# The first bytes of a two-layer adapter kernel in three transfers instead of two

## The chip, the cores and the metric

One core of one Trainium2 chip. The metric is the device time of one execution of the program, in microseconds, given as the median of several runs. The time of an execution is a little longer than the span of its instructions in the profile.

## The reference

Two conditional layers in float32, each added to its input. x has 8 x 128 = 1024 tokens of 512 features; there are 8 experts of rank 16.

```python
# layer 0: base product plus gated low-rank experts
base   = einsum('btd,od->bto', x, W)
logits = einsum('btd,ed->bte', x, Wr) + 5.0 * one_hot(expert of the sequence)
gates  = softmax over the top 2 of 8 logits, 0 elsewhere
h      = einsum('btd,erd->bter', x, A)
x      = x + base + 2.0 * einsum('bter,bte,eor->bto', h, gates, B)
# layer 1: a weight that is put together from eight integer tables
W1 = weight + sum_i scale_i * wscale_i * wq_i + scale . wzp
b1 = bias   + sum_i scale_i * bscale_i * bq_i + scale . wzp
x  = x + x @ W1.T + b1
```

## The kernel before

Features lie on the 128 partitions. The 512 features make four row blocks k (KC = 4), the 1024 tokens two halves h of 512, and a half has four token tiles of 128 (TPH = 4). The sum "x + ..." is folded into the weights by adding the identity to W0 and W1.

The products with W0 and W1 are split for accuracy: every operand v becomes v_hi (a cast by ScalarE or VectorE) and v_lo = v - v_hi (VectorE or GpSimd), and TensorE adds three products, hi*hi, hi*lo and lo*hi, in one accumulation bank. The low-rank h and the logits are one product of x with the table of A and Wr (136 columns, AG = 136), in plain float32; one call of `expert(n, k)` multiplies token tile n by the table of row block k and shows in the profile as two passes, each with a weight load (PEld) and a matmul (PE) of 136 columns, all with the line of `expert`, L550.

Each engine runs its own list in the order in which it is written, and waits for semaphores. The places that matter here:

- SyncE (`@block.sync`) issues all loads, one after the other, and later the stores. The tile `xwf` holds, by columns, the table of row block 0 (136), x of half 0 and row block 0 (512), W0 of row block 0 (512), and then the other row blocks. The first two transfers cut this row: `x0k0_t` is its first FIRST columns, `w0k0_t` the rest up to the end of W0's row block 0. The third is `x1k0_t`, x of the second half, row block 0; then come the other blocks of x and W0 (`xw_t`), the tables, and the weights of layer 1. The profile leaves out numbers in names: `x0k_t` is x0k0_t, `w0k_t` is w0k0_t, `x1k_t` is x1k0_t.
- TensorE (`@block.tensor`) begins with six matmuls of ones (L572). Then it waits for the first transfer and runs expert(0..3, 0), with a wait for the second transfer ahead of the third of them, and then `by_products(0, ...)`: four products w0_hi * act_hi (L584), four w0_hi * act_lo (L588), four w0_lo * act_hi (L592). After that come two products of the other half (L527 to L529) and the next row blocks in the same way.
- ScalarE casts x of row block 0 to act_hi in two pieces (L319, L321), the second with the semaphore `x_hi`; then W0's first 128 columns (L331) and x of the second half (L291).
- VectorE waits for the second transfer, casts W0's columns 128 to 511 (L470, semaphore `w0_first_hi`), adds the identity to the first 128 (L472), and forms act_lo (L382, `x_lo`) and w0_lo (L386, `w0_lo_s`).

Of the kernel before, what the change touches and what calls it, by code (L numbers as in the profile page):

```python
# [5 lines left out]
P = 128  # L6
BATCH = 8
SEQ = 128
D = 512
# [11 lines left out]
TPH = TILES // HALVES  # L21
ER = E * R
AG = ER + E
# [4 lines left out]
WQ_SLOTS = 6  # L28
SF = 3 * NW + KC
WARM = 6  # L30
FIRST = AG + D // 2


def cond_resid_kernel(nc, x0k0_t, w0k0_t, x1k0_t, xw_t, x1_t, agbe_t, w1_t, wq_t, small_t, out_t):
    fp32 = mybir.dt.float32
    f32r = mybir.dt.float32r
    bf16 = mybir.dt.bfloat16
# [7 lines left out]
    with ctx:  # L45
        def sb(name, shape, dt=fp32):
            return ctx.enter_context(nc.sbuf_tensor(name, shape, dt))

        def sem(name):
            return ctx.enter_context(nc.semaphore(name))  # L50
# [3 lines left out]
        xwf = sb("xwf", [P, AG + KC * 2 * D])  # L54
# [5 lines left out]
        act_hi = sb("act_hi", [P, 3, KC, TH], f32r)  # L60
# [58 lines left out]

        w0k0_in = sem("w0k0_in")  # L120
        x0k0_in = sem("x0k0_in")
        xw_in = [sem(f"xw_in{k}") for k in range(KC)]
        agbe_in = sem("agbe_in")
        x1k0_in = sem("x1k0_in")
# [8 lines left out]
        x_hi = sem("x_hi")  # L133
# [45 lines left out]
        def x_of(h, k):  # L179
            return xw[:, k, 1 if k else 0, :] if h == 0 else x1[:, k, :]  # L180
# [5 lines left out]
        def w0_of(k):  # L186
            return xw[:, k, 0 if k else 1, :]
# [6 lines left out]
        @block.sync  # L194
        def _(sp):
            def load_wq(j):
                if j >= WQ_SLOTS:

                    for k in range(2):
                        sp.wait_ge(dw[k], 2 * (j - WQ_SLOTS + 1))  # L200
                if j == 0:

                    for i in range(2):
                        sp.dma_start(wq[:, 0, i, :], wq_t[0, :, i, :]).then_inc(wq_first_in[i], 16)
                    return
                sp.dma_start(wq[:, j % WQ_SLOTS, :, :], wq_t[j]).then_inc(wq_in[j], 16)


            sp.dma_start(xwf[:, 0:FIRST], x0k0_t).then_inc(x0k0_in, 16)  # L209
            sp.dma_start(xwf[:, FIRST:AG + 2 * D], w0k0_t).then_inc(w0k0_in, 16)  # L210
            sp.dma_start(x1[:, 0, :], x1k0_t).then_inc(x1k0_in, 16)
            for k in range(1, KC):
                sp.dma_start(xw[:, k, :, :], xw_t[k - 1]).then_inc(xw_in[k], 16)
            sp.dma_start(agbe[:, :], agbe_t).then_inc(agbe_in, 16)
            sp.dma_start(small[:, :], small_t).then_inc(small_in, 16)
            sp.dma_start(x1[:, 1, :], x1_t[:, 0:D]).then_inc(x1_in[0], 16)
            sp.dma_start(x1[:, 2:KC, :], x1_t[:, D:]).then_inc(x1_in[1], 16)
            for q in range(PAIRS):
                sp.dma_start(w1[:, q, :], w1_t[q]).then_inc(w1_in[q], 16)
                for j in range(q * QUADS, (q + 1) * QUADS):  # L220
                    load_wq(j)
            for n, (h, o, c) in enumerate(OUT_PIECES):
                if n < len(OUT_PIECES) - 1:
                    sp.wait_ge(out_s, n + 1)
                else:
                    sp.wait_ge(last_out_s, 1)
                sp.dma_start(out_t[h, o, :, c], xw[:, o, h, c]).then_inc(out_stored, 16)
            sp.wait_ge(out_stored, 16 * len(OUT_PIECES))
# [57 lines left out]
        @block.scalar  # L286
        def _(act):
            nc.scalar.activation(tab[:, :], ones[:, 0:1], ACT.Sigmoid)

            def split_x(h, k):  # L290
                nc.scalar.copy(act_hi[:, h, k, :], x_of(h, k)).then_inc(x_hi, 1)  # L291

            def add_shift(q):
                act.wait_ge(w1_in[q], 16)
                nc.scalar.activation(w1[:, q, :], w1[:, q, :], ACT.Identity,  # L295
                                     bias=shift).then_inc(w1_shifted, 1)

            def evacuate(g):
                a, b = H_GROUPS[g]
                act.wait_ge(tile_mm, g + 1)  # L300
                nc.scalar.copy(hx[:, a:b, :].rearrange("p t c -> p (t c)"),  # L301
                               bank[H_GROUP_BANK[g]][:, 0:(b - a) * AG]).then_inc(hx_out, 1)

            def split_hgT(h):
                act.wait_ge(hgT_mm, h + 1)
                nc.scalar.copy(hgT_hi[:, h, :], bank[T_BANK][:, :]).then_inc(hgT_hi_s, 1)

            def split_y(n):
                h, m = n // KC, n % KC
                act.wait_ge(l0_mm, n + 1)  # L310
                nc.scalar.copy(act_hi[:, Y_SLOT[h], m, :], bank[L0_BANK[h][m]][:, :]).then_inc(y_hi, 1)  # L311

            def split_w1(k):
                act.wait_ge(dw[k], NW)
                nc.scalar.copy(w1_hi[:, k // 2, (k % 2) * D:(k % 2 + 1) * D],  # L315
                               w1[:, k // 2, (k % 2) * D:(k % 2 + 1) * D]).then_inc(w1_hi_s, 1)

            act.wait_ge(x0k0_in, 16)
            nc.scalar.copy(act_hi[:, 0, 0, 0:D // 2], x_of(0, 0)[:, 0:D // 2])  # L319
            act.wait_ge(w0k0_in, 16)  # L320
            nc.scalar.copy(act_hi[:, 0, 0, D // 2:D], x_of(0, 0)[:, D // 2:D]).then_inc(x_hi, 1)  # L321
            for k in range(KC):
                if k:
                    act.wait_ge(xw_in[k], 16)
                    split_x(0, k)
                    act.wait_ge(w0_diag, k)
                else:
                    act.wait_ge(w0_diag0, 1)

                c = slice(k * P, (k + 1) * P) if k < 2 else slice(0, D)  # L330
                nc.scalar.copy(w0_hi[:, k, c], w0_of(k)[:, c]).then_inc(w0_hi_s, 1)  # L331
                if k == 0:
                    act.wait_ge(x1k0_in, 16)
                    split_x(1, 0)
            act.wait_ge(agbe_in, 16)
            act.wait_ge(small_in, 16)
            nc.scalar.copy(sif[:, :], si[:, :]).then_inc(sif_s, 1)
            nc.scalar.copy(be_hi[:, :], be).then_inc(be_hi_s, 1)
            for k in range(1, KC):
                act.wait_ge(x1_in[k // 2], 16)  # L340
                split_x(1, k)
            act.wait_ge(shift_s, 1)
            add_shift(0)
            for g in range(len(H_GROUPS)):
                evacuate(g)
            act.wait_ge(gap_s, 1)
            for j, sign in ((0, -1.0), (1, 1.0)):
                nc.scalar.activation(wts[:, :, j], gap[:, :], ACT.Sigmoid, scale=sign).then_inc(wts_s, 1)
            add_shift(1)
            split_hgT(0)  # L350
            split_y(0)
            split_w1(0)
            split_y(1)
            split_w1(1)
            split_y(2)
            split_y(3)
            split_hgT(1)
            for n in range(KC, 2 * KC):
                split_y(n)
            split_w1(2)  # L360
            split_w1(3)
            act.wait_ge(b1_s, 1)

            for n, (h, o, c) in enumerate(OUT_PIECES[:-1]):
                act.wait_ge(l1_mm, n + 1)
                b = L1_BANK[h][o] if n < LAST_PIECE else LAST_BANK[n - LAST_PIECE]
                nc.scalar.activation(xw[:, o, h, c], bank[b][:, 0:c.stop - c.start], ACT.Identity,  # L367
                                     bias=b1[:, o:o + 1]).then_inc(out_s, 1)
# [156 lines left out]
        def _(pe):  # L525
# [19 lines left out]
            def expert(n, k):  # L545
                h, c = n // TPH, (n % TPH) * P
                g = [a <= n < b for a, b in H_GROUPS].index(True)
                a, b = H_GROUPS[g]

                return nc.tensor.matmul(bank[H_GROUP_BANK[g]][:, (n - a) * AG:(n - a + 1) * AG],  # L550
                                        x_of(h, k)[:, c:c + P], ag_of(k),
                                        start=k == 0 and n == a, stop=k == KC - 1 and n == b - 1)
# [42 lines left out]

            pe.wait_ge(x0k0_in, 16)
            for n in range(TPH):
                if n == TPH // 2:
                    pe.wait_ge(w0k0_in, 16)
                expert(n, 0)  # L600
            by_products(0, (1, 2, 3, 0))

# [120 lines left out]
```

## Time and profile before

| | us |
|---|---|
| median of 3 runs | 67.6 |
| lowest, highest | 67.01, 68.47 |
| the profiled execution | 67.1 |
| its span | 65.3 |
| TensorE matmul busy | 61.7 (95%) |
| VectorE, ScalarE, GpSimd busy | 44.6, 25.7, 11.1 |

Busy times are averages over the whole span; what a microsecond at one place is worth is read from the chain of work that ended last and from the timeline of that place.

### The profile page before, as it was taken

To read this page: it belongs to the slowest core of one execution; us is meant where nothing else is said; L and a number is where in the kernel's file an instruction comes from. 1 tells how busy PE (TensorE), PEld (TensorE's weight loads), DVE (VectorE), ACT (ScalarE), POOL (GpSimd) and SP (SyncE) were. 2 spreads that over 40 slices of the span, in tenths; PEclk is the share of its full clock that TensorE was granted. 3 is DMA by queue.
4 is the path that set the end of the run, shared out by engine and by line. 5 is a ranking of instruction groups with operands and counts; after the bars stand their busy time and mean duration, and the time that the engine had idled before them with its cause. 6 is when DMAs were issued, how large, how long until landed. Compare 5 with 4: busy or idle time off the path is not lost.

```text
span 65.3 us, 891 instructions
## 1 busy us (share of the span) xinstructions
PE 61.7 (95%) x306; PEld 51.3 (79%) x306; DVE 44.6 (68%) x97; ACT 25.7 (39%) x46; POOL 11.1 (17%) x26
## 2 busy tenths in 40 slices
PE   5999999999999999999999999999999999999930
PEld 2279888889999888888888888888888888888920
DVE  0029899997979499999999999999999400000020
ACT  5446459876113210810099238200011306944700
POOL 5000352798400000000029305000000000000000
PEclk9999999999999999999999999999999999999999
DMA  0899999999999999999991000000000000794462
GB/s 0 230 351 310 371 407 402 426 399 444 426 431 421 421 404 439 426 426 416 437 421 65 0 0 10 0 0 0 0 0 0 0 0 0 266 375 162 163 238 80
DMA packets 4323, 15.30 MB, mean 234 GB/s; under 512 B 608, under 2 KB 992, under 8 KB 3424
## 3 DMA queue, kind: packets, MB, share of 16 engines
q1 hardware_dynamic: 4320, 15.26, 59.6%
q8 instruction: 2, 0.03, 0.2%
q14 instruction: 1, 0.01, 0.0%
HBM read 13.16 MB, written 2.10 MB: 234 GB/s over the span
## 4 chain that ended last, share of the span: by engine, by line
PE 89%; DMA 5%; DVE 1%; SPq 1%; issue 0%; DVEq 0%
PE bank L529 21%; PE bank L527 21%; PE bank L528 21%; PE bank L550 12%; DMA xwf<-w0k_t 5%; PE bank L584 4%; PE bank L592 4%; PE bank L588 4%; PE bank L563 1%; DVE xwf L521 1%; SPq L209 1%; DVEq L520 0%
## 5 line engine op out<-in xcount | busy, mean ns | idle before, releaser
L414 DVE SCALAR_TENSOR_TENSOR w<-wq,wcoef,w 128x512 f32<-128x512 int32 x32 | 21.8, 746 | 0.4 <-DMA wq<-wq_t 0.3
L527 PE MATMUL bank<-act_hi,w_hi 128*128 128x512 f32 (+1 forms) x56 | 21.2, 379 | 0.0
L529 PE MATMUL bank<-act_hi,w_lo 128*128 128x512 f32 (+1 forms) x56 | 21.0, 375 | 0.0
L528 PE MATMUL bank<-act_lo,w_hi 128*128 128x512 f32 (+1 forms) x56 | 20.9, 374 | 0.0
L529 PEld LDWEIGHTS bank<-act_hi,w_lo 128*128 128x128 f32 x56 | 10.5, 188 | 1.9
L528 PEld LDWEIGHTS bank<-act_lo,w_hi 128*128 128x128 f32 x56 | 10.6, 188 | 1.8
L527 PEld LDWEIGHTS bank<-act_hi,w_hi 128*128 128x128 f32 x56 | 10.6, 188 | 1.8
L521 DVE TENSOR_SCALAR xwf<-bank,b 128x256 f32<-128x256 f32 x1 | 0.5, 484 | 10.6 <-PE bank L529 10.6
L311 ACT CAST act_hi<-bank 128x512 fp32r<-128x512 f32 x8 | 4.6, 593 | 7.4 <-PE bank L529 7.2
L367 ACT ACTIVATE xwf<-bank,b 128x512 f32<-128x512 f32 (+1 forms) x8 | 5.2, 663 | 5.1 <-PE bank L529 5.1
L315 ACT CAST w_hi<-w 128x512 fp32r<-128x512 f32 x4 | 2.5, 623 | 8.8 <-DVE w L414 8.8
L276 POOL TENSOR_TENSOR w_lo<-w,w_hi 128x512 fp32r<-128x512 f32 x2 | 2.6, 1342 | 16.7 <-ACT w_hi L315 16.7
L460 DVE TENSOR_TENSOR act_lo<-bank,act_hi 128x512 fp32r<-128x512 f32 x8 | 5.3, 687 | 0.1
L584 PE MATMUL bank<-act_hi,w_hi 128*128 128x512 f32 x12 | 3.5, 415 | 0.0
L470 DVE CAST w_hi<-xwf 128x384 fp32r<-128x384 f32 x1 | 0.4, 360 | 4.6 <-DMA xwf<-w0k_t 4.6
L572 PE MATMUL bank<-const-bfloat16-1.0 128*128 128x512 bf16 x6 | 2.7, 626 | 0.8 <-PEq L712 0.8
L301 ACT COPY hx<-bank 128x408 f32<-128x408 f32 (+1 forms) x3 | 1.4, 462 | 5.2 <-PE bank L550 5.2
L550 PE MATMUL bank<-agbe,x 128*128 128x136 f32 x24 | 3.4, 279 | 0.0
L295 ACT ACTIVATE w<-w,slen 128x1024 f32<-128x1024 f32 x2 | 2.3, 1153 | 2.5 <-DMA w<-w_t 2.4
L592 PE MATMUL bank<-act_hi,w_lo 128*128 128x512 f32 x12 | 3.2, 390 | 0.0
L588 PE MATMUL bank<-act_lo,w_hi 128*128 128x512 f32 x12 | 3.2, 390 | 0.0
L529 PE MATMUL bank<-hgT_hi,be_lo 128*128 128x512 f32 x8 | 3.1, 390 | 0.0
(67 smaller groups left out, 74.8 us busy)
## 6 DMA issues: line engine op xcount, KB each, us to landing
wq<-wq_t SPq DMA_DIRECT2D x7, 1024.0 KB, 14.5
out_t<-xwf SPq DMA_DIRECT2D x7, 256.0 KB, 2.1
xwf<-xw_t SPq DMA_DIRECT2D x3, 512.0 KB, 6.3
w<-w_t SPq DMA_DIRECT2D x2, 512.0 KB, 12.8
wq<-wq_t SPq DMA_DIRECT2D x2, 512.0 KB, 9.5
x<-x_t SPq DMA_DIRECT2D x1, 512.0 KB, 8.1
agbe<-agbe_t SPq DMA_DIRECT2D x1, 460.0 KB, 7.8
xwf<-w0k_t SPq DMA_DIRECT2D x1, 384.0 KB, 3.4
```

The source lines that it names most:

```text
L311: nc.scalar.copy(act_hi[:, Y_SLOT[h], m, :], bank[L0_BANK[h][m]][:, :]).then_inc(y_hi, 1)
L367: nc.scalar.activation(xw[:, o, h, c], bank[b][:, 0:c.stop - c.start], ACT.Identity, bias=b1[:, o:o + 1]).then_inc(out_s, 1)
L414: nc.vector.scalar_tensor_tensor(w1[:, q, c], wq[:, j % WQ_SLOTS, i % 2, c], wcoef[:, i:i + 1], w1[:, q, c], ALU.mult, ALU.add).then_inc(d ...
L460: nc.vector.tensor_tensor(act_lo[:, Y_SLOT[h], m, :], bank[L0_BANK[h][m]][:, :], act_hi[:, Y_SLOT[h], m, :].bitcast(fp32), ALU.subtract).t ...
L527: nc.tensor.matmul(dst, w_hi, a_hi, start=first, stop=False)
L528: nc.tensor.matmul(dst, w_hi, a_lo, start=False, stop=False)
L529: return nc.tensor.matmul(dst, w_lo, a_hi, start=False, stop=last)
L550: return nc.tensor.matmul(bank[H_GROUP_BANK[g]][:, (n - a) * AG:(n - a + 1) * AG], x_of(h, k)[:, c:c + P], ag_of(k), start=k == 0 and n == ...
L572: nc.tensor.matmul(bank[T_BANK][:, :], ones[:, 0:P], ones, start=True, stop=True)
L584: nc.tensor.matmul(bank[L0_BANK[0][m]][:, :], w0_hi[:, k, m * P:(m + 1) * P], act_hi[:, 0, k, :], start=k == 0, stop=False)
L588: nc.tensor.matmul(bank[L0_BANK[0][m]][:, :], w0_hi[:, k, m * P:(m + 1) * P], act_lo[:, 0, k, :], start=False, stop=False)
L592: nc.tensor.matmul(bank[L0_BANK[0][m]][:, :], w0_lo[:, k, m * P:(m + 1) * P], act_hi[:, 0, k, :], start=False, stop=False)
```

## The change

The row of the first bytes is cut in three places instead of two. The first transfer ends after the table and one token tile of x (FIRST = 136 + 128 columns instead of 136 + 256), a new second one brings the other three token tiles (384 columns), and the third W0's rows alone (512 columns instead of 768). TensorE runs one expert product, not two, ahead of its second wait, and that wait is for the new transfer. ScalarE casts 128 and then 384 columns of x, the second piece behind the new transfer. VectorE's code is the same; its wait is for the third transfer, with W0.

```diff
-FIRST = AG + D // 2
+FIRST = AG + P
...
+        x0k0_rest_in = sem("x0k0_rest_in")
...
             sp.dma_start(xwf[:, 0:FIRST], x0k0_t).then_inc(x0k0_in, 16)
-            sp.dma_start(xwf[:, FIRST:AG + 2 * D], w0k0_t).then_inc(w0k0_in, 16)
+            sp.dma_start(xwf[:, FIRST:AG + D], x0k0_rest_t).then_inc(x0k0_rest_in, 16)
+            sp.dma_start(xwf[:, AG + D:AG + 2 * D], w0k0_t).then_inc(w0k0_in, 16)
             sp.dma_start(x1[:, 0, :], x1k0_t).then_inc(x1k0_in, 16)
...
             act.wait_ge(x0k0_in, 16)
-            nc.scalar.copy(act_hi[:, 0, 0, 0:D // 2], x_of(0, 0)[:, 0:D // 2])
-            act.wait_ge(w0k0_in, 16)
-            nc.scalar.copy(act_hi[:, 0, 0, D // 2:D], x_of(0, 0)[:, D // 2:D]).then_inc(x_hi, 1)
+            nc.scalar.copy(act_hi[:, 0, 0, 0:P], x_of(0, 0)[:, 0:P])
+            act.wait_ge(x0k0_rest_in, 16)
+            nc.scalar.copy(act_hi[:, 0, 0, P:D], x_of(0, 0)[:, P:D]).then_inc(x_hi, 1)
...
             pe.wait_ge(x0k0_in, 16)
             for n in range(TPH):
-                if n == TPH // 2:
-                    pe.wait_ge(w0k0_in, 16)
+                if n == 1:
+                    pe.wait_ge(x0k0_rest_in, 16)
                 expert(n, 0)
             by_products(0, (1, 2, 3, 0))
...
         "x0k0_t": first[:, :FIRST],
-        "w0k0_t": first[:, FIRST:],
+        "x0k0_rest_t": first[:, FIRST:AG + D],
+        "w0k0_t": first[:, AG + D:],
```

On TensorE, at the start of its list, before the change (a row is one instruction or several alike, with the semaphores it waits for; each L550 row is one expert):

```order
L572 MATMUL bank<-const-bfloat16-1.0 128x512 x6
L550 MATMUL bank<-xwf 128x136 [waits x0k0_in]
L550 MATMUL bank<-xwf 128x136
L550 MATMUL bank<-xwf 128x136 [waits w0k0_in]
L550 MATMUL bank<-xwf 128x136
L584 MATMUL bank<-act_hi,w_hi 128x512 [waits w0_first_hi,x_hi]
```

The same place on TensorE after the change:

```order
L574 MATMUL bank<-const-bfloat16-1.0 128x512 x6
L552 MATMUL bank<-xwf 128x136 [waits x0k0_in]
L552 MATMUL bank<-xwf 128x136 [waits x0k0_rest_in]
L552 MATMUL bank<-xwf 128x136 x2
L586 MATMUL bank<-act_hi,w_hi 128x512 [waits w0_first_hi,x_hi]
```

The wait moves from the third expert to the second, and is for the new transfer; W0's own transfer is now waited for only through w0_first_hi.

On SyncE, at the start of the load list, before the change:

```order
L209 DMA xwf<-x0k_t 128x392
L210 DMA xwf<-w0k_t 128x768
L211 DMA x<-x1k_t 128x512
L213 DMA xwf<-xw_t 128x1024 x3
L214 DMA agbe<-agbe_t 128x920
```

The same place on SyncE after the change:

```order
L210 DMA xwf<-x0k_t 128x264
L211 DMA xwf<-x0k_rest_t 128x384
L212 DMA xwf<-w0k_t 128x512
L213 DMA x<-x1k_t 128x512
L215 DMA xwf<-xw_t 128x1024 x3
L216 DMA agbe<-agbe_t 128x920
```

One issue is added, and every load from W0's first rows on moves back by one place.

## Rows read from the trace of the kernel before

**Rows 1.** The page's chain that ended last, by engine and by line

```profile
PE 89%; DMA 5%; DVE 1%; SPq 1%; issue 0%; DVEq 0%
PE bank L529 21%; PE bank L527 21%; PE bank L528 21%; PE bank L550 12%; DMA xwf<-w0k_t 5%; PE bank L584 4%; PE bank L592 4%; PE bank L588 4%; PE bank L563 1%; DVE xwf L521 1%; SPq L209 1%; DVEq L520 0%
```

**Rows 2.** That chain in order of time: start us, us, what

```profile
1.17 3.36 DMA xwf<-w0k_t
4.58 1.27 PE bank L550 x4
5.85 1.02 PE bank L584 x4
6.87 0.93 PE bank L588 x4
```

**Rows 3.** Timeline of TensorE, 0 to 9 us: start, us, instructions, [idle before]

```profile
0.77 2.72 PE L572 MATMUL bank<-const-bfloat16-1.0 128*128 128x512 bf16 x6 [0.77 <-PEq L712]
...
3.19 0.95 PEld L550 LDWEIGHTS bank<-xwf 128*128 128x128 f32 x4 [0.61 <-DMA xwf<-x0k_t]
...
4.57 0.95 PEld L550 LDWEIGHTS bank<-xwf 128*128 128x128 f32 x4 [0.43 <-DMA xwf<-w0k_t]
...
5.42 1.01 PEld L584 LDWEIGHTS bank<-act_hi,w_hi 128*128 128x128 f32 x4
...
6.47 0.88 PEld L588 LDWEIGHTS bank<-act_lo,w_hi 128*128 128x128 f32 x4
...
7.40 0.89 PEld L592 LDWEIGHTS bank<-act_hi,w_lo 128*128 128x128 f32 x4
```

**Rows 4.** The same timeline, ScalarE and VectorE

```profile
4.55 0.41 ACT L321 CAST act_hi<-xwf 128x256 fp32r<-128x256 f32 x1 [0.98 <-DMA xwf<-w0k_t]
4.56 0.36 DVE L470 CAST w_hi<-xwf 128x384 fp32r<-128x384 f32 x1 [4.56 <-DMA xwf<-w0k_t]
...
5.07 0.69 DVE L382 TENSOR_TENSOR act_lo<-xwf,act_hi 128x512 fp32r<-128x512 f32 x1
...
5.68 0.69 DVE L386 TENSOR_TENSOR w_lo<-xwf,w_hi 128x512 fp32r<-128x512 f32 x1
5.86 0.62 ACT L291 CAST act_hi<-x 128x512 fp32r<-128x512 f32 x1 [0.41 <-DMA x<-x1k_t]
...
6.51 0.69 DVE L382 TENSOR_TENSOR act_lo<-x,act_hi 128x512 fp32r<-128x512 f32 x1
```

**Rows 5.** The page's granted clock, in tenths, by 40 slices of the span

```profile
PEclk9999999999999999999999999999999999999999
```

**Rows 6.** Weight loads of line L550: ns min/median/max, first and last start

```profile
L550 PEld LDWEIGHTS bank<-agbe,x x24: 190/190/190, 18.3 to 21.6; 128*128 128x128 f32 x24
...
L550 PEld LDWEIGHTS bank<-xwf x8: 286/337/338, 3.2 to 5.2; 128*128 128x128 f32 x8
```

**Rows 7.** Timeline of SyncE's issues

```profile
0.74 0.38 SPq L209 DMA_DIRECT2D xwf<-x0k_t  x1
1.17 0.43 SPq L210 DMA_DIRECT2D xwf<-w0k_t  x1
1.65 0.42 SPq L211 DMA_DIRECT2D x<-x1k_t  x1
2.11 1.38 SPq L213 DMA_DIRECT2D xwf<-xw_t  x3
```

**Rows 8.** The page's DMA issues: KB, us from issue to landing (xw_t: median of three)

```profile
xwf<-xw_t SPq DMA_DIRECT2D x3, 512.0 KB, 6.3
...
xwf<-w0k_t SPq DMA_DIRECT2D x1, 384.0 KB, 3.4
x<-x1k_t SPq DMA_DIRECT2D x1, 256.0 KB, 4.2
...
xwf<-x0k_t SPq DMA_DIRECT2D x1, 196.0 KB, 2.4
```

**Rows 9.** The view of waits: who waited for whom, us in total, times, longest

```profile
ACT w L295 <- DMA w<-w_t: 2.4, 1, 2.4
...
DVE lg L424 <- ACT hx L301: 0.9, 1, 0.9
...
DVE w L414 <- DMA wq<-wq_t: 0.3, 1, 0.3
```

More of the change, by code:

```diff
@@ L30, with cond_resid_kernel @@
 WARM = 6
-FIRST = AG + D // 2
-def cond_resid_kernel(nc, x0k0_t, w0k0_t, x1k0_t, xw_t, x1_t, agbe_t, w1_t, wq_t, small_t, out_t):
+FIRST = AG + P
+def cond_resid_kernel(nc, x0k0_t, x0k0_rest_t, w0k0_t, x1k0_t, xw_t, x1_t, agbe_t, w1_t, wq_t, small_t, out_t):
     fp32 = mybir.dt.float32
```

## The prediction

> **What bounds the kernel now.** I read the chain that ended last first, since it says which engine's time is the kernel's time. [rows 1] give TensorE 89% of it and one transfer, W0's first rows with the second half of x, another 5%. In order of time [rows 2] the chain is that transfer up to 4.53 us and then TensorE to the end. So the kernel is a TensorE stream whose end is set by when it starts running without a break; what the change can give or take lies before that.
>
> Then the start of the stream. [rows 3]: six warm-up matmuls of ones, the first two expert products from 3.19, a break of 0.43 us (the bracket at 4.57: the second transfer), the other two experts, and at 5.42 the first weight load of the W0 products at L584. I use that load as the mark M: it was 5.42, and everything behind it follows with no break that [rows 2] or [rows 3] show. The two experts behind the break take 5.42 - 4.57 = 0.85, so an expert costs about 0.43 there.
>
> Third, what else the mark needs. [rows 4]: VectorE casts W0's columns from 4.56, 0.36 long, so w0_first_hi is there at 4.92 and has 0.50 us to spare; ScalarE's second x cast ends at 4.96. Behind the mark, x_lo is ready at 5.07 + 0.69 = 5.76 and used at 6.47, w0_lo at 5.68 + 0.69 = 6.37 and used at 7.40. Before the change, then, the experts set the mark, and the data for it had half a microsecond in hand.
>
> **The clock.** The page's granted clock is at its top in every slice [rows 5], but the durations show two levels. [rows 6]: the same weight load takes 338 ns before the mark and 190 later; six 512-column warm-up matmuls take 2.72 us, 0.45 each, while four such at L588 take 0.93, 0.23 each. That is 1.2 GHz at first and 2.4 GHz later. The four loads at L584 stretch over 6.47 - 5.42 = 1.05, 0.12 more than the 0.93 of four at the high level, so the rise came soon after the mark, in its first or second matmul. Up to the rise TensorE had run from 0.77 with the one break.
>
> **The change part by part.**
> 1. First transfer 132 KB in place of 196 KB. It landed 0.74 + 2.4 = 3.14 [rows 7, 8]. Smaller, it lands between 2.9 (64 KB less, at the pace of the 384 KB behind it, 1.39 us, gives 0.23) and 3.14. Gain nothing: the warm-up matmuls run until about 3.4 [rows 3] and cover it.
> 2. The break. Expert 0 holds TensorE to 3.19 + 0.43 = 3.62. Experts 1 to 3 wait for the new second transfer; call its landing r. Three experts behind a wait take 3 x 0.43 = 1.28, and 4.57 was 0.04 after the landing, so M = r + 1.32. With no break at all M would be 5.42 - 0.43 = 4.99, and 0.43 is the most that can be won. The point of no gain is r = 4.10.
> 3. r itself. By bytes: 384 KB took 1.39 us between two landings (3.14, 4.53), so the boundary at 324 KB in all lies 128 KB past the first, 0.46, at 3.60. From the other side: the 256 KB of x1k took 5.85 - 4.53 = 1.32 [rows 8], a slower 5.2 us a MB; 192 KB at that pace behind 3.14 gives 4.13. I take 3.8, nearer to the first, because its row is about these very bytes, with some allowance for 128 more rows to move.
> 4. W0's first rows come third, landing at w. The bytes ahead of them are the same 580 KB, so w is at least 4.53. The issue on SyncE is one slot later (1.65 instead of 1.17, [rows 7]): if landing followed issue, w = 5.01. I take 4.75. VectorE's cast ends 0.39 after w, and the mark needs some 0.03 more: M is at least w + 0.42 = 5.17. The point of no gain is w = 5.00.
> 5. So M = max(3.8 + 1.32, 4.75 + 0.42) = max(5.12, 5.17) = 5.17, 0.25 earlier than 5.42.
> 6. What 0.25 there is worth at the end. Work moved ahead of the rise runs at half pace: if the rise stays where it was, 0.25 us of it saves 0.13; if the rise comes 0.25 earlier too, all 0.25. I take 0.2.
> 7. ScalarE's casts. 128 columns and then 384 instead of twice 256: from the 0.40 of 256 and the 0.62 of 512 [rows 4] 384 take 0.51. x_hi comes at about r + 0.55 = 4.35 instead of 4.96, and releases nothing, because both users also need W0's cast. It costs nothing: ScalarE was idle there.
> 8. VectorE's line behind w: x_lo at 5.76 + 0.22 = 5.98, w0_lo at 6.59, still ahead of the users (6.2 and 7.1 with the new mark).
> 9. The extra issue on SyncE (0.42 long, 0.46 with its gap). Every later load is issued 0.46 later, and up to 0.46 of it may reach the landing. x1k: used by the cast at 5.86, whose x_lo ends at 7.20 against its use at about 8.3, one microsecond in hand. VectorE waited 0.3 for a wq piece, but then stood 0.9 at the router for TensorE's own output [rows 9], so 0.46 more is absorbed. ScalarE waited 2.4 for the second half of the L1 weight; nothing on TensorE waits for that in [rows 2]. Price nothing; if the covers were gone it would be 0.46 at the most. One semaphore and one wait more on TensorE replaces one: nothing.
>
> Sum: -0.2 us. The profiled execution took 67.1 us (span 65.3, 1.8 around it), so 66.9 on that footing. It was the second fastest of four; the four (67.1, 68.47, 67.01, 67.6) have a mean of 67.5, and the three timed ones a median of 67.6. A new median falls about the mean, so **67.3 us** is what I give. The runs themselves spread by 1.46 us, about 2%, and 2% is also about what a measurement of this kernel can tell from no change.
>
> A rule speaks against the change. [rows 8] show 2.4 us for the first 196 KB, far more than the 0.23 that 64 KB are worth, so most of it doesn't scale. The Trainium skill (DMA: Bandwidth & Descriptors, "Rules for kernel authors") says to coalesce many small transfers into a large one, and its "Anatomy of one DMA" gives a fit of 2.0 us plus bytes over 436 GB/s, for transfers that another engine issues. By that fit the first row would be 2.5 (the trace agrees, 2.4), and the 384 KB 2.9 (the trace differs, 3.4). An estimate by it, with fixed parts that overlap, puts r at 1.17 + 2.45 = 3.62, which would end the break altogether and put the sum at a gain of 0.2 to 0.4; the rule taken without the overlap is the first rival.
>
> **The rivals.**
> *The transfers land one by one, each at a price of its own (slower).* The landings of the second and third transfer came 1.39 and 1.32 us behind the one before, and the second xw_t (issued at about 2.11 + 0.48, median 6.3 to its landing [rows 7, 8]) at 8.9, two transfers behind 5.85, so 1.5 each: almost the same for 384 KB, 256 KB and 512 KB, as if 128 rows cost 1.3 whatever their length. Then r = 3.1 + 1.3 = 4.4 and w = 5.7: the mark is at max(5.72, 6.12) = 6.12, after the old time of the rise. Four matmuls at 0.23 then end at 7.04 instead of 6.47, 0.57 later: 67.7 on the profiled footing, 68.1 on the mean. It decides from r = 4.10 or w = 5.00 on. Against it: the bytes are the same, and nothing says that the 196 KB cost a slot of 1.3.
>
> *The later slot eats the gain (no change).* r is right, but w follows the issue: w = 5.01, M = 5.43. The break only moves from the experts to W0's cast: 67.1, or 67.5 on the mean. For it: the second and third issues are 0.48 apart. Against it: by 4.5 us the queue is behind with bytes, not with issues (issue to landing grows from 2.4 to 3.4 to 4.2).
>
> *The rise of the clock moves.* Without the break TensorE is busy from 0.77 on; should the rise come with the experts, at about 4.6, the experts end by 4.8, but the mark still waits for W0's cast: w + 0.42, 4.95 with w at its least, 5.17 with mine. All four matmuls behind it then take 0.23, so they end at 5.88 to 6.10 instead of 6.47, 0.37 to 0.59 won: 66.6 with the middle of it, or 67.0 on the mean. For it: the spread of 1.46 us between equal runs must come from somewhere, and the start is the one stretch at half pace. Against it: the break is only 0.43. The Trainium skill (TensorE: Matmul & The Clock Gate, "Part 1") states that the same kernel shows 6, 11 or 14 slow matmuls in different runs; by that the place of the rise is mostly chance and would blur the result rather than shift it. No run so far shows it, since only one has a trace.
>
> **How the numbers follow.** Forecast (0 to 0.43 won, 67.1 to 67.5 on the mean) 0.5; one by one 0.2; later slot 0.18; earlier rise 0.12. Since any of these can be measured on the profiled footing or on the mean, the range goes from the earlier rise on the former, 66.6, to the one-by-one case on the latter, 68.1; a median of few runs with a spread of 1.46 falls outside some 2 times in 10. None of the cases reaches 2% (1.35 us), so faster by over 2% gets 0.04, slower 0.04 and the rest 0.92, the two small shares for a rise of the clock that is far off in either set of runs.
>
> **What would show it.** After: the wait behind the first expert ends between 3.6 and 4.1; W0's cast begins at 4.6 to 4.9; the first L584 load (L586 there) at 5.0 to 5.3; the break of 0.43 gone or under 0.2 in all; TensorE unbroken behind. Wrong if the second transfer lands after 4.10, if W0 lands after 5.0, if a new break stands ahead of the W0 products, or if weight loads of 338 ns go on well past 6 us.

## The result and the profile after

The changed kernel is slower by 0.6%: 67.41 us (median of 22, 66.99 to 67.95) against 67.09 for the kernel before in as many runs, ratio 1.0061 with a 95% interval of 1.0039 to 1.0084. Comparisons leave disturbed runs out; where no ratio stands below, too few runs were left, and the time of the profiled execution is given (that of e7 was itself a disturbed one). That of the changed kernel took 67.48 us, its span is 65.7 (65.3 before), so the traces differ by 0.4 us, which is also 0.6% of 67.1; the medians as they stand differ by 0.32.

First the chain that ended last, by engine and line, on the page of the changed kernel (answers to [rows 1]):

```profile
PE 83%; DMA 7%; SPq 2%; DVE 2%; ACT 1%; issue 1%; DVEq 0%
PE bank L529 21%; PE bank L530 21%; PE bank L531 21%; PE bank L552 10%; DMA x<-x1k_t 7%; PE bank L586 3%; PE bank L594 3%; PE bank L590 3%; PE bank L565 2%; DVE act_lo L384 1%; ACT act_hi L293 1%; DVE xwf L523 1%; SPq L211 1%; SPq L212 1%; SPq L210 1%
```

The transfer on the chain is another one: not W0's, but x1k, x of the second half, which had a microsecond in hand before. The page's DMA issues (to [rows 8]) show why:

```profile
xwf<-xw_t SPq DMA_DIRECT2D x3, 512.0 KB, 7.3
...
xwf<-w0k_t SPq DMA_DIRECT2D x1, 256.0 KB, 2.7
x<-x1k_t SPq DMA_DIRECT2D x1, 256.0 KB, 4.8
...
xwf<-x0k_rest_t SPq DMA_DIRECT2D x1, 192.0 KB, 2.5
xwf<-x0k_t SPq DMA_DIRECT2D x1, 132.0 KB, 2.2
```

The three transfers that were cut land early: 0.74 + 2.2 = 2.9, 1.17 + 2.5 = 3.7, 1.65 + 2.7, about 4.4, so that W0 is there even 0.1 before its old time. The next ones land late: x1k at 2.11 + 4.8 = 6.9 (5.85 before), the second row block at 3.06 + 7.3 = 10.4 (8.9 before). They were issued only 0.46 later. The timeline of the changed kernel, weight loads of TensorE (to [rows 3]):

```profile
2.98 2.04 PEld L552 LDWEIGHTS bank<-xwf 128*128 128x128 f32 x8 [0.40 <-DMA xwf<-x0k_t]
...
4.94 0.77 PEld L586 LDWEIGHTS bank<-act_hi,w_hi 128*128 128x128 f32 x4
...
5.76 0.88 PEld L590 LDWEIGHTS bank<-act_lo,w_hi 128*128 128x128 f32 x4
...
8.40 0.19 PEld L529 LDWEIGHTS bank<-act_hi,w_hi 128*128 128x128 f32 x1 [0.84 <-ACT act_hi L293]
...
9.83 0.30 PEld L586 LDWEIGHTS bank<-act_hi,w_hi 128*128 128x128 f32 x2 [0.20 <-ACT act_hi L293]
```

The break between the experts is gone: eight loads in one piece, and the mark (the first weight load of the W0 products, L586 here) at 4.94 instead of 5.42. At L590 the stream is 0.71 ahead of before. Then it stands for 0.84 at the first product of the other half, since x1k's cast comes late, and for 0.20 at the next row block. At the low-rank experts (15.61 on the chain, 15.52 before) the whole gain is spent. The second place lies further on, in the timeline of VectorE and of the transposes (`ident,hg`), here of the changed kernel and then of the kernel before:

```profile
17.93 2.74 DVE L416 SCALAR_TENSOR_TENSOR w<-wq,wcoef,w 128x512 f32<-128x512 int32 x4
...
21.02 2.08 DVE L416 SCALAR_TENSOR_TENSOR w<-wq,wcoef,w 128x512 f32<-128x512 int32 x3 [0.35 <-DMA wq<-wq_t]
...
23.02 0.22 DVE L426 TENSOR_TENSOR lg<-hx,lbias 128x64 f32<-128x64 f32 x1
...
26.98 0.42 PEld L565 LDWEIGHTS bank<-ident,hg 128*128 128x128 f32 x4 [0.52 <-issue]
```

```profile
16.41 2.74 DVE L414 SCALAR_TENSOR_TENSOR w<-wq,wcoef,w 128x512 f32<-128x512 int32 x4
...
19.50 2.08 DVE L414 SCALAR_TENSOR_TENSOR w<-wq,wcoef,w 128x512 f32<-128x512 int32 x3 [0.34 <-DMA wq<-wq_t]
...
22.46 0.23 DVE L424 TENSOR_TENSOR lg<-hx,lbias 128x64 f32<-128x64 f32 x1 [0.89 <-ACT hx L301]
...
26.43 0.57 PEld L563 LDWEIGHTS bank<-ident,hg 128*128 128x128 f32 x4
```

VectorE's table additions (L416, L414 before) began at 16.41 before, and now begin 1.5 us later, since they stand behind the first half of the L1 weight, which landed at 16.1 instead of 14.6. VectorE's wait for a wq piece is as short as it was, but ends at 21.02 instead of 19.50. The 0.9 that it stood at the router [rows 9] is gone, the router starts at 23.02 instead of 22.46, and hg isn't ready when TensorE comes to the transposes: on the chain they end at 27.64 instead of 27.24, where the stream had been only 0.08 behind at their start (26.88, 26.80). So this pair of traces puts 0.1 of the 0.4 us on the row blocks and 0.3 on VectorE; more traces, below, show that the split isn't firm.

Last, the pace of the loads from 4 to 9 us (the columns after the times are busy us of PE, PEld, DVE, ACT, POOL, then granted clock, DMA share and GB/s), changed kernel and then kernel before:

```profile
4.00:9.00 5.00, 4.56 (x21) 3.63 (x22) 2.45 (x5) 1.17 (x3) 0.00 (x0) 1.00 0.88 290
```

```profile
4.00:9.00 5.00, 4.89 (x21) 3.98 (x20) 4.01 (x9) 2.36 (x6) 0.56 (x2) 1.00 1.00 352
```

The difference is 0.31 MB in 5 us, at the 410 GB/s of the time after (both kernels) 0.75 us. The landings are later by more than that, 1.5, since a transfer lands with the last of sixteen DMA engines: the second row block had fifteen done at 9.6 and the last at 10.4, against 8.7 and 8.9 before (semaphore records of the traces). SyncE's issues grow slow in the same stretch:

```profile
4.54 0.83 SPq L217 DMA_DIRECT2D small<-small_t  x1
...
5.41 1.13 SPq L218 DMA_DIRECT2D x<-x_t  x1
```

Before, these two took 0.45 and 0.59.

### The profile page after: what moved, and what is told of

Read it like the earlier page. It is cut to its first block, busy times and chain, and to the rows that moved or that the text cites. A ratio compares the mean times of both kernels' runs of the same rounds, so it can differ in the third digit from the quotient of the medians.

```text
span 65.7 us, 892 instructions
## 1 busy us (share of the span) xinstructions
PE 61.7 (94%) x306; PEld 50.8 (77%) x306; DVE 44.6 (68%) x97; ACT 25.8 (39%) x46; POOL 11.0 (17%) x26
## 3 DMA queue, kind: packets, MB, share of 16 engines
q1 hardware_dynamic: 4464, 15.26, 59.2%
## 4 chain that ended last, share of the span: by engine, by line
PE 83%; DMA 7%; SPq 2%; DVE 2%; ACT 1%; issue 1%; DVEq 0%
PE bank L529 21%; PE bank L530 21%; PE bank L531 21%; PE bank L552 10%; DMA x<-x1k_t 7%; PE bank L586 3%; PE bank L594 3%; PE bank L590 3%; PE bank L565 2%; DVE act_lo L384 1%; ACT act_hi L293 1%; DVE xwf L523 1%; SPq L211 1%; SPq L212 1%; SPq L210 1%
## 5 line engine op out<-in xcount | busy, mean ns | idle before, releaser
L416 DVE SCALAR_TENSOR_TENSOR w<-wq,wcoef,w 128x512 f32<-128x512 int32 x32 | 21.8, 745 | 0.4 <-DMA wq<-wq_t 0.3
L530 PEld LDWEIGHTS bank<-act_lo,w_hi 128*128 128x128 f32 x56 | 10.6, 188 | 1.8
L523 DVE TENSOR_SCALAR xwf<-bank,b 128x256 f32<-128x256 f32 x1 | 0.5, 484 | 10.6 <-PE bank L531 10.6
L384 DVE TENSOR_TENSOR act_lo<-x,act_hi 128x512 fp32r<-128x512 f32 x4 | 2.6, 700 | 1.4 <-ACT act_hi L293 1.4
L586 PE MATMUL bank<-act_hi,w_hi 128*128 128x512 f32 x12 | 3.4, 404 | 0.0
L388 DVE TENSOR_TENSOR w_lo<-xwf,w_hi 128x512 fp32r<-128x512 f32 x4 | 3.3, 825 | 0.0
L590 PE MATMUL bank<-act_lo,w_hi 128*128 128x512 f32 x12 | 3.2, 392 | 0.0
## 6 DMA issues: line engine op xcount, KB each, us to landing
wq<-wq_t SPq DMA_DIRECT2D x7, 1024.0 KB, 14.6
w<-w_t SPq DMA_DIRECT2D x2, 512.0 KB, 12.7
```

Source lines behind the costliest of these rows:

```text
L388: nc.vector.tensor_tensor(w0_lo[:, k, :], w0_of(k), w0_hi[:, k, :].bitcast(fp32), ALU.subtract).then_inc(w0_lo_s, 1)
L416: nc.vector.scalar_tensor_tensor(w1[:, q, c], wq[:, j % WQ_SLOTS, i % 2, c], wcoef[:, i:i + 1], w1[:, q, c], ALU.mult, ALU.add).then_inc(d ...
L530: nc.tensor.matmul(dst, w_hi, a_lo, start=False, stop=False)
L586: nc.tensor.matmul(bank[L0_BANK[0][m]][:, :], w0_hi[:, k, m * P:(m + 1) * P], act_hi[:, 0, k, :], start=k == 0, stop=False)
L590: nc.tensor.matmul(bank[L0_BANK[0][m]][:, :], w0_hi[:, k, m * P:(m + 1) * P], act_lo[:, 0, k, :], start=False, stop=False)
```

## The experiments

Theories: **A**, cutting the head of the load list slows what is queued behind it; rivals for the cause of the slow loads: **B**, the earlier start of the engines disturbs them; **C**, short rows; **D**, the later issue slot; **P**, where the inputs lie. For the price: **R** and **V**, VectorE's lateness.

All eighteen runs, each with one trace, and the pace from the view just shown, for two stretches. "On ScalarE" means issued from its queue. A time in place of a ratio has behind it the median of the kernel before in the same set of runs.

| run | head of the list, KB | GB/s, 4 to 9 us | GB/s, 3 to 10 us | ratio (95%) or time (before) |
|---|---|---|---|---|
| before | 196, 384 | 352 | 356 | 1 |
| changed | 132, 192, 256 | 290 | 318 | 1.0061 (1.0039 to 1.0084) |
| a1 changed again | the same | 300 | 323 | 67.64 us, one run (66.78) |
| e1 old waits | the same | 306 | 324 | 1.0122 (1.0018 to 1.0226) |
| e6 one source | the same | 324 | 325 | 1.0104 (1.0060 to 1.0148) |
| f1, h1 router moved | the same | 319, 317 | 335, 329 | 1.0337 (1.0276 to 1.0398), 1.0072 (1.0036 to 1.0108) |
| f4 paced | the same | 325 | 334 | 1.0037 (0.9987 to 1.0088) |
| f3 other cut | 196, 128, 256 | 344 | 325 | 1.0120 (1.0081 to 1.0159) |
| h2 four cuts | 132, 192, 128, 128 | 318 | 317 | 1.0086 (1.0043 to 1.0130) |
| e2 x whole | 324, 256 | 349 | 351 | 1.0019 (0.9971 to 1.0068) |
| e3 tile, rest | 132, 448 | 387 | 381 | 1.0045 (0.9999 to 1.0090) |
| e4 spare tensor | 196, 384 | 348 | 361 | 0.9984 (0.9938 to 1.0031) |
| e7 small third | 196, 384, 38 | 340 | 347 | 68.55 us (67.05) |
| p1 VectorE late | 196, 384 | 343 | 345 | 1.0038 (0.9996 to 1.0080) |
| e5, e9 x1k on ScalarE | 132, 192, 256 | 407, 404 | 403, 400 | 67.37, 67.53 us (66.78, 67.05) |
| f2 x1k on ScalarE, later | 132, 192, 256 | 359 | 351 | 70.55 us (66.94) |
| h4 small on ScalarE | 132, 192, 256 | 352 | 343 | 67.76 us (67.07) |
| h5 small on ScalarE | 196, 384 | 331 | 347 | 1.0026 (0.9975 to 1.0078) |

A caution for the times: in e1, e5, e9, f2, h4 and h5 the profiled execution is 2.0 us longer than its span, in all others 1.8. So 0.2 us (0.3%) of the times of these six lies outside the trace, and no run shows why.

**The changed kernel again, and its loads without its waits.** a1 has no edit; e1:

```diff
                 if n == 1:
                     pe.wait_ge(x0k0_rest_in, 16)
+                if n == TPH // 2:
+                    pe.wait_ge(w0k0_in, 16)
```

and ScalarE casts 256 and 256 columns, the second behind W0, as before. The second expert and the first cast still wait for the new transfer.

> The changed kernel again, for a second trace. If the late landing of x of the second half (6.92 us, 4.8 behind its issue, on one of sixteen DMA engines) belongs to the change, it lands again at 6.5 or later and TensorE waits at L529 again (0.3 us or more). If it was chance of one execution, it lands at about 5.9, as before, and the first products of the other half start without a wait.

> The three transfers of the change, but TensorE and ScalarE wait as before (second pair of experts and second x cast behind W0). Theory A, the loads themselves are slowed by being cut in three: x of the second half lands late all the same (6.5 or later), and the time is that of the changed kernel or a little more, ratio 1.005 to 1.012. Rival B, the earlier start of TensorE or of the casts disturbs the loads: x of the second half lands at about 5.9 and the time is that of the kernel before, ratio 0.998 to 1.003.

In a1 x1k landed at 2.11 + 3.6 = 5.7, so that landing alone isn't the cause, but the row blocks were as late (3.06 + 7.5 = 10.6) and the gap at the transposes as long (0.5). Its mark was at 5.09, but its four loads at L586 took 1.40 us against 0.77, so that it reached L590 at 6.58, behind the kernel before: the rise of TensorE's clock from the low to the high level came later, and ate the gain.

How much of the gain at the start is the change, and how much is chance? Four traces have the head of the kernel before with its waits (before, e4, h5, p1), six the head of the change with its waits (changed, a1, e6, f1, h1, f4). Within each kind TensorE's list is the same up to the low-rank experts:

| us | two transfers | three transfers |
|---|---|---|
| mark | 5.42, 5.02, 4.97, 5.25 | 4.94, 5.09, 5.26, 5.03, 5.46, 5.33 |
| first load of act_lo (L588 before, L590) | 6.47, 5.83, 5.79, 6.05 | 5.76, 6.58, 6.07, 6.54, 6.52, 6.62 |
| first load of agbe,xwf (low-rank experts) | 15.13, 14.44, 14.64, 14.69 | 15.22, 15.38, 15.01, 15.26, 15.16, 15.50 |

The gain of 0.48 at the mark was against the latest of four marks. Over these traces the change moves the mark by less than it varies by itself, and some 0.5 us is already lost at the low-rank experts.

e1 shows the loads slow with the old waits; the window of e1:

```profile
4.00:9.00 5.00, 5.00 (x22) 4.06 (x23) 2.54 (x6) 1.57 (x5) 0.00 (x0) 1.00 0.91 306
```

x1k landed at 6.64, as theory A said, and B falls: the loads are slow without the early start of the engines.

**Where the head is cut.** e2, e3 and f3 change FIRST and the waits that go with it; h2 cuts W0's rows at half and VectorE waits for both halves:

```diff
e2  -FIRST = AG + D // 2      +FIRST = AG + D        (two transfers, one x cast, no wait between experts)
e3  -FIRST = AG + D // 2      +FIRST = AG + P        (two transfers, second wait behind one expert)
f3  -FIRST = AG + P           +FIRST = AG + D // 2   (three transfers, second wait behind two experts)
h2  -sp.dma_start(xwf[:, AG + D:AG + 2 * D], w0k0_t)
    +sp.dma_start(xwf[:, AG + D:AG + D + D // 2], w0k0_t)
    +sp.dma_start(xwf[:, AG + D + D // 2:AG + 2 * D], w0k0b_t)
```

> Two transfers, cut elsewhere: the table with all four token tiles of x (324 KB), then W0's rows (256 KB); one x cast, no wait between the experts. The number of transfers and every later issue are those of before. Theory A (one transfer and one issue more cost the later loads): x of the second half lands by 6.0, no wait at the first products of the other half, and the start, one unbroken piece from about 3.6, gives a ratio of 0.994 to 1.000. Rival C (short rows at the head, whatever their number, slow the later loads): x of the second half lands after 6.4, ratio 1.003 or more.

> Two transfers, the first as short as in the changed kernel (table and one token tile, 132 KB), the second all the rest with W0 (448 KB); experts 1 to 3 wait for the second. Theory A (a transfer more ahead of the row blocks slows them): the loads keep the pace of before, about 350 GB/s from 4 to 9 us where the changed kernel had 290 to 300; the time is that of before plus one expert behind the wait, ratio 1.000 to 1.008. Rival C (short rows at the head slow them): about 300 GB/s in that stretch, ratio above 1.008.

> Three transfers, cut at other places: table with two token tiles (196 KB, as before), the other two tiles (128 KB), W0's rows (256 KB). Theory A' (any cut of the head into three on this queue): about 300 GB/s from 4 to 9 us, the load of the second block of x's other half lands at 13.4 or later, ratio 1.003 to 1.010. Rival (this cut's sizes): about 350 GB/s, that load at 12.1 to 12.6, and the break between the experts shorter than before, ratio 0.995 to 1.001.

> The changed kernel with W0's rows cut in two as well (twice 128 KB): four transfers at the head. Theory A' (each cut costs the loads behind it a like amount): the load of x's second block of the other half lands at 14.3 or later (12.1 before, 13.6 with three transfers), ratio 1.010 to 1.020. Rival E (one slow episode that any change of the head's order or length moves about, of no fixed size): it lands at 12.5 to 13.9, ratio 1.004 to 1.010.

With two transfers the loads keep their pace (349, 387), even with the same short first transfer, so C in that form falls. One sign spoke for C all the same: in e2 x1k landed at 6.6. But that landing is a poor sign: it lies between 5.1 and 6.6 with two transfers and between 5.6 and 7.1 with more. With three transfers the pace isn't kept: f3 loses its time earlier, W0 landing at 1.65 + 3.9 = 5.55, and TensorE stands there for 1.0 us. Its 344 from 4 to 9 us is above what was expected and hides that; from 3 to 10 us it has 325:

```profile
3.00:10.00 7.00, 6.21 (x27) 5.10 (x26) 3.22 (x8) 2.44 (x6) 0.50 (x1) 1.00 0.94 325
```

A fourth cut costs no more than the third (317 against 318 to 335 from 3 to 10 us; the load of the second block of x's other half landed at 12.9, as rival E said, against 13.6), so there is no fixed price for each cut. None of the other cuts beats the kernel before: e2 starts its experts at 3.80 and ends within the noise, and e3 breaks for 1.36 us behind its first expert.

**The slot, the place in memory, the row distance.** e7 moves one line; e4 adds an input that nothing reads; e6 reads all three transfers from one tensor:

```diff
e7  +sp.dma_start(small[:, :], small_t)       (ahead of x1k0_t; the old line goes)
e4  +"spare_t": first[:, AG + P:AG + D],
e6  -sp.dma_start(xwf[:, 0:FIRST], x0k0_t)    +sp.dma_start(xwf[:, 0:FIRST], first_t[:, 0:FIRST])   (and so on)
```

> The kernel before with the 38 KB load of the small tables moved up from eighth to third place: one transfer more ahead of x of the second half and of the row blocks, and nothing cut. Theory A: as in the changed kernel, about 300 GB/s from 4 to 9 us, the row blocks and the weight tables land about a microsecond later than before, ratio 1.003 to 1.010. Rival C (it is the cut and its short rows): about 350 GB/s, the row blocks 0.1 to 0.4 later, ratio 0.999 to 1.003.

> The kernel before with one more input tensor of the size of the new second transfer, which nothing reads: only the places of the other inputs in the chip's memory can differ. Theory A: nothing changes, 350 GB/s from 4 to 9 us, ratio 0.998 to 1.002. Rival P (the changed kernel's inputs lie elsewhere, and are read more slowly there): 300 GB/s in that stretch, ratio 1.004 to 1.010.

> The changed kernel with its three transfers read from one tensor, the rows 4640 bytes apart, instead of three dense ones. Rival P' (the dense small tensors are read slowly because of how their rows lie in the chip's memory): 340 GB/s or more from 4 to 9 us, ratio 0.996 to 1.002. Theory A' (cutting the head in three, wherever it is read from): about 290 to 320 GB/s, ratio 1.004 to 1.010.

The windows of e7, then of e4:

```profile
4.00:9.00 5.00, 4.66 (x15) 3.74 (x14) 3.85 (x9) 2.24 (x5) 0.49 (x1) 1.00 0.99 340
```

```profile
4.00:9.00 5.00, 5.00 (x25) 4.03 (x23) 3.38 (x8) 2.22 (x5) 0.49 (x1) 1.00 1.01 348
```

e7 has as many transfers ahead of x1k as the changed kernel, and the same issue times, and its loads keep nearly the old pace: the slot and the mere count, D, aren't it (its TensorE time can't be used, only its loads: its weight loads took 0.33 us each until past 8 us). Neither is a shift of the other inputs in memory (e4), nor the row distance (e6, 324 and still slower).

**Another queue, and a later issue.** In e5 and e9 ScalarE issues x1k at its start (e9's line stands behind its first activation, but the issue came at 0.79 all the same, so it repeats e5); in f2 between its first two casts, at 2.99. In h4 (on the changed kernel) and h5 (on the one before) it issues the small tables. f4 makes SyncE wait:

```diff
e5  -sp.dma_start(x1[:, 0, :], x1k0_t)     +act.dma_start(x1[:, 0, :], x1k0_t)
h4  -sp.dma_start(small[:, :], small_t)    +act.dma_start(small[:, :], small_t)
f4  +sp.wait_ge(x0k0_rest_in, 16)          (ahead of the first row block)
```

> The changed kernel, with x of the second half issued by ScalarE ahead of its table load, so that the SyncE list from the other row blocks on has its old issue times. Theory D, the later issue slot is what makes x of the second half and the row blocks late: both land as before or earlier (5.9 and 7.4), no wait at the first products of the other half, ratio 0.993 to 0.999. Theory A (the DMA engines are slowed by the cut itself): the landings stay spread over engines, the second half or the row blocks still come 1 us late, ratio 1.002 to 1.008.

> The changed kernel with x of the second half issued by ScalarE behind its first activation, at about 2.2 us, so that the first transfers keep the chip's memory to themselves. Theory A (one transfer less on the SyncE queue ahead of the row blocks): no stretch of slow loads, 380 GB/s or more from 4 to 9 us, W0's products begin at about 5.0 as in the changed kernel and nothing waits behind them, ratio 0.990 to 0.997. If the slow stretch comes back all the same, about 300 GB/s and a ratio of 1.003 to 1.010, then the queue isn't it, and the gain in the run with ScalarE's early issue came from the later start of the first transfer.

> The changed kernel with x of the second half issued by ScalarE between its two first casts, at about 3.3, behind the first landing. Theory Q (the SyncE queue, full of head transfers, is what slows the row blocks): 380 GB/s or more from 4 to 9 us, the first transfers land at 2.9, 3.7 and 4.4 as in the changed kernel, no wait behind W0's products, ratio 0.990 to 0.998. Rival S (the slow stretch comes with the first landings being early, wherever x of the second half is issued): about 300 GB/s, ratio 1.003 to 1.010.

> The changed kernel with the 38 KB load of the small tables issued by ScalarE at the very start, everything else on SyncE as it was. Theory Q'' (a second queue at work in the start takes the slow stretch away, as in the two runs with x of the second half issued by ScalarE, at 404 and 407 GB/s): 380 GB/s or more from 4 to 9 us, the first transfer at 3.0 to 3.4 since 38 KB share its time, ratio 0.992 to 1.000. Rival (there it was x of the second half being out of the queue): about 300 GB/s and a ratio of 1.003 to 1.010.

> The kernel before with the small tables issued by ScalarE at the start. Theory Q'': the loads run at 380 GB/s or more from 4 to 9 us, but the start is set by the first two transfers as before, ratio 0.995 to 1.003. Rival: 350 GB/s as before and the same ratio; a first landing later by 0.3 us or more would show as 1.004 or more.

> The changed kernel with SyncE waiting for the landing of its second transfer, at about 3.7, before it issues the first row block (2.58 in the changed kernel). Theory Q' (too many transfers queued at once slow each other): the stretch from 4 to 9 us runs at 350 GB/s or more although every load is issued 1.2 us later, the row blocks land no later than in the changed kernel, ratio 0.998 to 1.004. Rival: the later issue is simply added, the row blocks land up to 1.2 us later still, ratio 1.010 to 1.025.

With x1k in the very first burst the loads behind the head run fastest (404 and 407). The DMA issues of e5:

```profile
xwf<-xw_t SPq DMA_DIRECT2D x3, 512.0 KB, 5.4
...
x<-x1k_t ACTq DMA_DIRECT2D x1, 256.0 KB, 3.4
xwf<-w0k_t SPq DMA_DIRECT2D x1, 256.0 KB, 3.6
xwf<-x0k_rest_t SPq DMA_DIRECT2D x1, 192.0 KB, 3.4
xwf<-x0k_t SPq DMA_DIRECT2D x1, 132.0 KB, 3.1
```

But then the first transfer lands at 3.85 instead of 2.9 and W0 at 5.25, and the start loses what the rest gains: e5's span, 65.3, is that of the kernel before. Issued at 2.99 (f2), x1k landed 7.2 us later, and TensorE stood for it until 11.65; W0, at 5.8, was late too, and weight loads still took 0.33 us until past 9, so f2 prices no single cause.

The small tables in its place (h4, h5) give no gain in time, so a second queue as such isn't the cure. But they make the two heads alike; the windows of h4, then of h5:

```profile
3.00:10.00 7.00, 5.92 (x27) 5.04 (x26) 4.09 (x10) 3.17 (x7) 1.45 (x2) 1.00 0.96 343
```

```profile
3.00:10.00 7.00, 7.00 (x31) 5.31 (x30) 4.07 (x9) 3.00 (x7) 0.80 (x2) 1.00 0.94 347
```

So the cut alone isn't enough to slow the loads; in h4 it was W0 that landed late, at 5.6, and TensorE stood for 1.3 us ahead of its products. f4 stays open: its interval reaches from no change to 0.9%; its row blocks, issued 1.0 later, landed only 0.3 later (the second at 10.7).

**The price behind the start.** f1 puts the router ahead of the third and fourth pair of additions, h1 ahead of one addition; p1, on the kernel before, only makes VectorE late:

```diff
h1  -add_delta(0, 3)
     route()
    -add_delta(1, 3)
    +add_pair(0, 3)
p1  +for i in range(2):
    +    nc.vector.tensor_tensor(spare[:, i, :], x_of(0, 0), x_of(0, 0), ALU.add)
     dve.wait_ge(wcoef_s, 1)
```

> The changed kernel with VectorE's router moved ahead of the third pair of table additions, so that it no longer queues behind the wait for the second wq piece. Theory R (the loss is a late wq piece that holds the router, and so the transposes on TensorE): the router starts when TensorE's experts end, at about 22.5 instead of 23.0, the gap of 0.3 to 0.5 us at the transposes goes, 0.3 us less than the changed kernel, ratio to the kernel before 0.998 to 1.003. Rival (the loss sits at the start, in the waits for x of the second half and for the row blocks): nothing changes, ratio 1.004 to 1.010.

> The changed kernel with the router moved up by one addition only, so that it can start when TensorE's experts end although the second wq piece is late; VectorE gets no idle time for it. Theory R: the router starts at about 22.5, the gap of 0.3 us at the transposes is gone and nothing is added behind, so the ratio to the kernel before falls from 1.006 to 1.000 to 1.003. Rival: the late row blocks alone carry the loss, ratio still 1.004 to 1.008.

> The kernel before with two spare 512-column additions on VectorE (0.69 us each, nobody reads them) right ahead of the table additions, so that these begin about 1.4 us later, as in the changed kernel (17.93 instead of 16.41), while every load is as before. Theory V (VectorE's lateness has a price of its own on TensorE): a gap of 0.2 to 0.5 us opens at the transposes or at the first product that waits for y_lo, ratio 1.003 to 1.007. Rival: the time in which VectorE stood still (0.3 for a table piece, 0.9 at the router) swallows it, no gap, ratio 0.998 to 1.002.

R fell. The gap at the transposes goes, as it said, but it comes back at the next place where TensorE needs VectorE, act_lo of the first layer's output; the waits of f1 and of h1:

```profile
PEld bank L528 <- DVE act_lo L462: 1.9, 1, 1.9
```

```profile
PEld bank L528 <- DVE act_lo L462: 0.5, 1, 0.5
```

f1 made it worse, because VectorE then stood 2.7 us ahead of the router with nothing to do. So it isn't the order but the late start of the additions that opens the gap. The traces with VectorE's old order agree: where the additions begin by 17.2 (before, e2 to e7, e9, h2, h4, h5) the gap at the transposes is 0.05 to 0.21, where they begin from 17.7 to 18.2 (changed, a1, e1, f3, f4, p1) it is 0.23 to 0.77; only f2, late as a whole, stands apart. p1 makes VectorE late by itself, with a head in two transfers; its timeline and its waits:

```profile
18.11 4.72 DVE L415 SCALAR_TENSOR_TENSOR w<-wq,wcoef,w 128x512 f32<-128x512 int32 x7
22.75 0.21 DVE L425 TENSOR_TENSOR lg<-hx,lbias 128x64 f32<-128x64 f32 x1
```

```profile
PEld bank L566 <- issue: 0.8, 1, 0.8
...
PE bank L566 <- DVE hg L450: 0.4, 1, 0.4
```

Its additions begin at 18.11 (1.7 later than in the trace before, 1.2 of it the two spare additions, the rest its own later loads), the gap opens at the transposes, and the time rises by 0.38% (0.25 us), more than half of the 0.4 us; the interval, 0.9996 to 1.0080, just includes no change. So the gap is shown, its price in time nearly so.

## Why the prediction was wrong

The time, 67.41, lies in the range and close to my 67.3, but that is luck: I took the 0.2 off a mean of 67.5 for the kernel before, which over 22 runs measures 67.09. The sign was wrong: I forecast a small gain, and the change costs 0.4 us.

Steps 1 to 4, the head, were right in their numbers: r = 3.7 (3.8 taken), w = 4.4 in the first trace and 4.5 to 5.0 in the five others of this head and its waits (4.75 taken, with 4.53 as the least), mark 4.94 to 5.46 (5.17 taken). Step 5 then set the mark against one trace, "0.25 earlier than 5.42". The kernel before's own list of TensorE has it at 4.97 to 5.25 in e4, h5 and p1, so the gain at the mark isn't shown. The first and second rival, the transfers one by one and the later slot, did not come.

Step 6, what the head is worth: chance. With nearly the same mark, L590 was reached at 5.76 in one trace and 6.58 in the other, by where the clock rose: loads of 0.77 us for four at L586 against 1.40. Here the sentence of the Trainium skill (TensorE: Matmul & The Clock Gate, "Part 1"), that the number of slow matmuls differs between runs of one kernel, is borne out by two traces of one kernel. The third rival, an earlier rise, came in the first of them and not in the second. The first load of 0.19 us stands at 4.5 to 6.0 in the four traces with two transfers and at 4.8 to 6.9 in the six with three. That the change itself delays the rise is neither shown nor excluded, and no run holds the rise in place.

Step 9 failed: "Price nothing; if the covers were gone it would be 0.46 at the most." I let the later loads move by their issue, 0.46. In the pair of traces they moved by 1.1 (x1k) and 1.5 (row blocks, and with them the L1 weights and the tables), because the whole queue ran slower: 317 to 335 GB/s from 3 to 10 us in the nine traces of such kernels, against 345 to 381 in the six with two transfers. The cover of one microsecond at x1k was then too thin, and the 0.9 at the router, which I had used to absorb the wq piece alone, was used up by VectorE's whole line being late. I also looked only at the piece that VectorE waited for, not at when its additions begin: a wait of 0.35 us looks the same in both traces, and hides that everything ahead of it moved by 1.5. The kernel before happened to give the earliest landings of those six (the second block of x's other half at 12.1, the others 12.4 to 12.9, the nine 12.7 to 13.9), so the usual shift is nearer to 0.8.

The rule of the Trainium skill that speaks against the change (DMA: Bandwidth & Descriptors, "Rules for kernel authors", coalesce small transfers) gave the right sign by another way than I weighed it: the cut transfers themselves were not slower, those behind them were.

Shown: from 3 to 10 us the loads slow down when the head is cut in three or four on this queue, in all nine traces of such kernels with x1k on the same queue and the tables where they were, whatever the waits, the source layout or the place of the cut; and a VectorE that starts its additions late opens the gap at the transposes. Not shown: why the queue slows. It isn't the number of transfers ahead (e7), the short first one (e3), or a shift in memory (e4). Nor is it the sizes of the cut transfers one after another by themselves: h4 has the same three on the same queue, and only the 38 KB of the small tables moved to ScalarE, and its pace is that of h5 with two. Not firm either is how the 0.4 us divide between the late row blocks, VectorE and the rise of the clock: e6 lost time in its median (1.0104) although the gap at the transposes didn't open in its trace.

## What to carry to other kernels

A cut that brings the first bytes earlier can be paid by the transfers behind it: read the landings of the next five loads, not only of those that were cut, before calling it free. A wait's length says nothing about the slack of what stands ahead of it: when an engine shifts as a whole, look for the next place where the bound engine needs it. If its lateness is the cause, another order on that engine only moves the gap. And one trace of a start is no reference: before a gain of a quarter of a microsecond is read off it, trace the old start several times.

## What the runs showed of the hardware that was not expected

- In the first 9 us single packets take far longer than their size: a 4096-byte packet takes 159 ns as a rule, and up to 1.29 us in the changed kernel and 1.43 in the one before; of those that start after 9 us none takes more than 0.5 us in any of the traces (packet records). As a transfer ends with its last packet, one of sixteen DMA engines can hold it: x1k's had fifteen done at 5.67 and the last at 6.92.
- Such packets are there in every trace, and fall in different places: on the row blocks, on W0 (f3, h4), or on the first transfer (e5, whose loads afterwards ran at 407 GB/s).
- Two queues did not share evenly: x1k, issued by ScalarE at 2.99 behind five SyncE transfers, saw its first packet at 6.66 and landed at 10.2 (f2).
